# Two attention layers and two FFNs on eight cores: the late products of the first attention reordered, the second attention's keys stacked in six pieces, small products put between its row maxima

## The chip, the cores and the metric

The kernel runs on all 8 cores of one Trainium2 chip. Each core takes one of eight sequences and runs the same program; nothing passes between cores. The metric is the device time in microseconds of the slowest core, as the median of the runs. TensorE is called PE, VectorE DVE, ScalarE ACT, GpSimd POOL, and SyncE, which here only issues transfers, SP.

## The reference

Each core gets x of 256 tokens by 512 features and returns an array of that shape. Four layers follow each other, each as `x = layernorm(x + layer(x))`:

```
1. latent attention, 32 heads: low-rank q and kv, rotary part, an indexer that keeps
   128 keys of each query (causal), softmax, output product
2. FFN with 4-bit weights, 512 -> 1376 -> 512: silu(x Wg) * (x Wu), then Wd, in float16
3. grouped attention: 32 query heads in 8 groups of 4, head size 16, no mask:
   softmax(q k / 4) v, then Wo and a bias
4. linear layer with a LoRA part, each output column divided by its norm, times a magnitude
```

Layers 1, 3 and 4 are float32, so most products are done in two parts: a high part (a copy rounded to fp32r) and a low part (what is left), with three products hi·hi, hi·lo and lo·hi.

## The kernel before

The 256 tokens are two blocks t of 128 rows. A core has eight PSUM banks of 512 columns, called by number (`PS[:, n, :]`). There is no planner: every engine runs a program written out by hand, in order, and waits on semaphores. An instruction that waits therefore holds everything behind it on its engine.

**End of the first attention.** `STEPS` lists 16 steps (chunk of four heads c, block t), step 13 the last of block 0, step 15 the last of all. In round i of the main loop of `tensor_attention` PE makes the scores of step i, transposes the probabilities of step i-2, projects step i-5 into the accumulator of its block (`o_project`, six products of 512 columns) and, in odd rounds, multiplies two steps with the latents (`attend`). At the end, round 17 projects steps 12 and 13 and then attends steps 14 and 15; rounds 19 and 20 project 14 and 15. `heads_added(t)` on DVE then adds the accumulator to x and takes the statistics, POOL takes the power for the standard deviation (`gpsimd_rstd`), `normalise(t)` on DVE scales, `x1_transpose(t)` on PE transposes, and ACT and DVE write the block as two float16 parts (`x1_transposed`, x1h and x1l). Between them PE runs filler products (`tensor_occupy`). After `attention_done` the FFN starts: for each of 11 units m, `products` makes gate (kind 0) and up (kind 1), eight products of 256 columns each, into `y_bank`; POOL dequantises the down weights (`weight`, `weight_lo`).

**Second attention.** After the FFN's norm, PE transposes x (`x2_transpose`), then projects keys, queries and values (`project_k`, `project_q` for four groups g and two blocks, `project_v`), and between them the four products of the column norm of layer 4 (`column_norm`). ACT writes the high part of each (`k_parts`, `q_parts`), DVE the low one. Keys are written twice, once for each half of the heads, with the other half multiplied by zero (`hpar`). SP then stacks them: `ks` has, on partitions 0 to 31, 32 to 63 and 64 to 95, the parts hi, lo, hi of the keys, three transfers for each block; `qs` has hi, hi, lo of the queries, three transfers for each block and pair of groups (a unit). Every transfer of those goes to 32 partitions, in runs of 512 bytes.

From there the work runs in 16 slots i of four units. `row_maxima(i)` makes two products of 512 columns into the three banks `GS`; DVE takes the row maxima of each (`row_maximum`, L1617). After each unit of 4 slots `max_rows` transposes the maxima on PE, ACT and DVE split them (`mhi`, `mlo`), and SP writes them into rows 96 to 99 of `qs`, so that `transposed_scores(i)` (L783) gives scores with the maximum taken off; ACT exponentiates them (`exps`, L1216), and PE multiplies with the values (`g_attend`, L798). Row maxima run `AHEAD` = 8 slots ahead of the transposed scores. `spread_norm` (L697) stands after the seventh slot of row maxima. Output product, norm, the linear layer (`linear`, with `x3_hi` and `x3_lo`) and the last norm follow.

Of the kernel before, what the change touches and what calls it, by code (L numbers as in the profile page):

```python
# [7 lines left out]
F32 = mybir.dt.float32  # L8
# [4 lines left out]
F32R = mybir.dt.float32r  # L13
# [55 lines left out]
AHEAD = 8  # L69
# [22 lines left out]
def build_in(nc, ctx, a, out):  # L92
# [107 lines left out]
    hpar = sb(l1w, "hpar", [P, 2])  # L200
# [27 lines left out]
    khi = sb(gqa, "khi", [P, 2, S], F32R)  # L228
    klo = sb(gqa, "klo", [P, 2, S], F32R)
    qhi = sb(gqa, "qhi", [P, G, S], F32R)  # L230
    qlo = sb(gqa, "qlo", [P, G, S], F32R)
    v32 = sb(gqa, "v32", [P, 2, KVH, 32])
    qs = sb(gqa, "qs", [P, PAIRS, UNIT, 2, S], F32R)
# [10 lines left out]
    x3Th = sb(gqa, "x3Th", [P, KT, P], F32R)  # L244
    x3Tl = sb(gqa, "x3Tl", [P, KT, P], F32R)
# [10 lines left out]
    KB, VB, QBANKS, NORMB = 1, 5, (3, 6, 7, 4), 2  # L256
    SPREADB = 6
    LORAB = DB + 1
    XB = 2
# [36 lines left out]
    def unit_of(i):  # L296
        unit, p2 = divmod(i, UNIT)
        t, pair = divmod(unit, PAIRS)
        return unit, p2, slice(t * P, (t + 1) * P), pair
# [29 lines left out]
    def fold_o_bank(c, p):  # L329
        i = 2 * c + p + 1  # L330
        if i <= 2:
            return (PTB, ACCB + 1)[i - 1]
        return SPARE if i % 2 else QB
# [141 lines left out]

    def tensor_attention():
# [42 lines left out]
        def p_transpose(i):  # L519
# [6 lines left out]
            if j and i < N - 1:  # L526
                pe.wait_ge(sem("fold_o"), i + 1)
# [48 lines left out]
        def fold_o(i):  # L576
            c, p = divmod(i - 1, 2)
            if i <= 2:
                tensor_fold_o(c, p, [(sem("fold_q"), 2)])
            elif i % 2:  # L580
# [12 lines left out]
        for i in range(N + 5):  # L593
# [53 lines left out]
    def tensor_ffn():  # L647

        def products(m, kind):
            v = 2 * m + kind  # L650
            if v == 0:
                pe.wait_ge(sem("x1T"), NT)
# [28 lines left out]
    def tensor_gqa():  # L681

        def column_norm():
            pe.wait_ge(sem("norm_sums"), 3)
            pe.wait_ge(sem("ones"), 1)
            pe.wait_ge(sem("y_act"), 4 * FM)
            pe.wait_ge(sem("whole_sum"), 2 * FM)
            for j in range(KT):
                m = pe.matmul(PS[:, NORMB, j:j + 1], sq[:, 0, j * P:(j + 1) * P], ones[:, 0:1], start=True, stop=True)
            m.then_inc(sem("norm_ps"), 1)  # L690
# [21 lines left out]
        def project_k(t):  # L712
# [3 lines left out]
            if t:  # L716
                pe.wait_ge(sem("klo"), 2 * t)
# [17 lines left out]
        def project_v(t):  # L735
            cols = slice(t * P, (t + 1) * P)
            pe.wait_ge(sem("y16"), NT)
            for k in range(KT):
                m = pe.matmul(PS[:, VB, cols], x2T[:, k, cols], wkv[:, k, P:2 * P], start=(k == 0), stop=(k == KT - 1))
            if t == NT - 1:  # L740
                m.then_inc(sem("v_ps"), 1)

        def row_maxima(i):
            unit, p2, rows, pair = unit_of(i)
            if i == 0:
                for t in range(NT):
                    pe.wait_ge(sem(f"ks{t}"), 48)
                pe.wait_ge(sem("ccol"), 1)  # L750
                pe.wait_ge(sem("qlo"), G * (NT - 1) + 1)
            if p2 == 0:
                pe.wait_ge(sem(f"qs{unit}"), 48)
            for a_ in range(2):
                n = 2 * i + a_
                if n >= len(GS):
                    pe.wait_ge(sem("gmax"), n - len(GS) + 1)
                pe.matmul(PS[:, GS[n % len(GS)], :], qs[0:96, pair, p2, a_, rows],  # L758
                          ks[0:96, p2, :, :].rearrange("p a n -> p (a n)"), start=True, stop=True).then_inc(sem("gs"), 1)

# [10 lines left out]
        def transposed_scores(i):  # L771
            unit, p2, rows, pair = unit_of(i)
# [6 lines left out]
            for blk in range(2):  # L779
                if i >= 1:  # L780
                    pe.wait_ge(sem("gexp"), 2 * (i - 1) + blk + 1)
                for a_ in range(2):
                    m = pe.matmul(PS[:, GT[blk], a_ * S:(a_ + 1) * S], ks[0:100, p2, a_, blk * P:(blk + 1) * P],  # L783
                                  qs[0:100, pair, p2, :, rows], start=True, stop=True)
# [71 lines left out]
        def linear(t):  # L856
# [4 lines left out]
            for part in range(2):  # L861
                pe.wait_ge(sem("x3T"), 2 * t + part + 1)
                for k in range(2 * part, 2 * part + 2):
                    pe.matmul(bank, x3Th[:, k, :], Wfh[:, k, :], start=(k == 0), stop=False)
                    pe.matmul(bank, x3Th[:, k, :], Wfl[:, k, :], start=False, stop=False)
                    m = pe.matmul(bank, x3Tl[:, k, :], Wfh[:, k, :], start=False, stop=(k == KT - 1))
# [8 lines left out]
        tensor_occupy(10, PS[:, KB, :], inth[:, 0, 0:P], Wdh[:, 0, :])  # L875
        x2_transpose(0)
        project_k(0)
# [5 lines left out]
        column_norm()  # L883
# [3 lines left out]
        project_v(0)  # L887
        project_v(1)
        pe.wait_ge(sem("klo"), 2 * NT)
        tensor_occupy(3, PS[:, KB, S:2 * S], wq[:, 0, 0:P], x2T[:, 0, :])  # L890
        for i in range(AHEAD):
            row_maxima(i)
            if i == UNIT:
                max_rows(0)
            if i == UNIT + 2:
                spread_norm()
        for i in range(SLOTS):
# [3 lines left out]
            if n > UNIT and n <= SLOTS and n % UNIT == 0:  # L901
                max_rows(n // UNIT - 1)
# [194 lines left out]
    def scalar_ffn():  # L1097
# [42 lines left out]
        def key_ones():  # L1140
            act.wait_ge(sem("tables2"), 64)
# [19 lines left out]
    def scalar_gqa(inter_hi, y_half):  # L1161
# [21 lines left out]
        def q_parts(t, g):  # L1183
            cols = slice(t * P, (t + 1) * P)
            act.wait_ge(sem("q_ps"), G * t + g + 1)
            act.activation(qhi[:, g, cols], PS[:, QBANKS[g], cols], ACT.Copy, scale=float(HD ** -0.5)).then_inc(sem("qhi"), 1)
# [25 lines left out]
        def exps(i):  # L1212
            unit, p2, rows, pair = unit_of(i)
# [18 lines left out]
        def x3_hi(t):  # L1232
            if t >= 1:
                act.wait_ge(sem("lin"), t)
# [887 lines left out]
```

## Time and profile before

| | us |
|---|---|
| median of 3 runs (lowest to highest) | 311.49 (311.34 to 313.37) |
| the profiled execution's own time | 311.57 |
| its span, slowest core | 310.2 |
| spans of all cores | 305.6 to 310.2 |
| PE busy | 271.9 (88%) |
| DVE busy | 200.2 (65%) |
| ACT busy | 163.9 (53%) |
| POOL busy | 130.5 (42%) |

The span runs from the first to the last instruction of the slowest core; 1.4 us of the execution's time lie outside of it. Busy shares are averages over stages with different limits, and PE's includes filler products that compute nothing. The chain that ended last is PE for 51%, DVE 24%, ACT 10%, and "issue" for 9%, time in which the engine waited for nothing that the profile shows.

### The profile page before, as it was taken

How to read it: one execution, taken by the hardware profiler on the slowest of the kernel's cores; microseconds unless marked ns; L12 is line 12 of the kernel's file. 1: busy time of each engine (PE TensorE's matmuls, PEld its weight loads, DVE VectorE, ACT ScalarE, POOL GpSimd, SP SyncE). 2: the span in 40 equal slices, each digit the busy share in tenths (PEclk: the TensorE clock that was granted, in tenths of full speed). 3: DMA queues.
4: the chain of work that ended last, by engine and by line, in shares of the span. 5: the costliest groups of instructions: out<-in, count | busy, mean ns of one | idle time of the engine just before them, and what ended most of it. 6: DMA issues, size and time to landing. Idle time of an engine off the chain costs nothing.

```text
span 310.2 us, 4875 instructions; the slowest of 8 cores (305.6 to 310.2 us)
## 1 busy us (share of the span) xinstructions
PE 271.9 (88%) x1634; PEld 203.9 (66%) x1634; DVE 200.2 (65%) x529; ACT 163.9 (53%) x406; POOL 130.5 (42%) x118
## 2 busy tenths in 40 slices
PE   0999997878799999999998888998887989999983
PEld 0998997657396969677656555565665945645462
DVE  0005789968299999999652558675765358923564
ACT  1013454666975657574583348678772303886310
POOL 0001024966757264553242046675773307980001
PEclk9999999979799999999999997999999995999999
DMA  6999768998038759273700008600000892000001
GB/s 175 316 332 344 229 217 243 292 262 290 2 122 255 167 191 260 101 251 126 218 0 2 0 18 273 238 1 2 0 0 5 133 141 29 6 3 2 0 0 68
DMA packets 23336, 41.21 MB, mean 133 GB/s; under 512 B 2250, under 2 KB 11883, under 8 KB 22672
## 3 DMA queue, kind: packets, MB, share of 16 engines
q1 hardware_dynamic: 23124, 40.58, 45.3%
q10 hardware_dynamic: 188, 0.33, 0.4%
q8 instruction: 13, 0.21, 0.3%
q14 instruction: 11, 0.09, 0.1%
HBM read 37.92 MB, written 0.56 MB: 124 GB/s over the span
## 4 chain that ended last, share of the span: by engine, by line
PE 51%; DVE 24%; ACT 10%; issue 9%; POOL 3%; DMA 2%; DVEq 0%; ACTq 0%; POOLq 0%
PE PS L397 5%; PE PS L515 4%; DVE gmax L1617 4%; PE PS L471 3%; PE PS L798 2%; DVE acc L1329 2%; PE PS L730 2%; PE PS L530 2%; ACT prob L1046 2%; PE PS L545 2%; DMA XT<-in_xT 2%; DVE top L1327 2%; PE PS L783 2%; DVE prob L1463 2%; PE PS L461 2%
## 5 line engine op out<-in xcount | busy, mean ns | idle before, releaser
L1769 POOL TENSOR_TENSOR prob<-prob,rsum 128x512 f32<-128x512 f32 (+1 forms) x16 | 25.5, 1595 | 33.0 <-DVE rsum L1470 32.7
L1046 ACT ACTIVATE prob<-prob,nmax 128x128 f32<-128x128 f32 (+1 forms) x64 | 28.3, 444 | 12.3 <-DVE nmax L1463 12.3
L515 PE MATMUL PS<-kT,qT 128*128 128x128 f32 (+1 forms) x128 | 24.9, 337 | 4.8 <-POOL qT L1760 2.5
L515 PEld LDWEIGHTS PS<-kT,qT 128*128 128x128 f32 x128 | 19.3, 191 | 13.8 <-issue 12.6
L1760 POOL TENSOR_TENSOR qT<-r 64x512 f32<-64x512 f32 x16 | 20.4, 1275 | 13.7 <-DVE r L1451 12.5
L658 PE MATMUL PS<-x1h,ints 128*128 128x256 f16 x88 | 22.0, 286 | 4.7 <-ACT half L1112 2.1
L1054 ACT ACTIVATE pT<-PS 128x512 f32<-128x512 f32 (+1 forms) x16 | 12.9, 809 | 20.7 <-PE PS L530 20.6
L1617 DVE TENSOR_REDUCE gmax<-PS 128x2 f32<-128x512 f32 x32 | 19.7, 680 | 4.9 <-PE PS L758 4.8
L1725 POOL TENSOR_TENSOR rstd<-stat,minus_half 128x1 f32<-128x1 f32 x8 | 4.4, 552 | 41.8 <-DVE stat L1348 41.8
L659 PE MATMUL PS<-x1l,ints 128*128 128x256 f16 x88 | 21.9, 284 | 0.0
L471 PE MATMUL PS<-wt_o,wt_v 128*64 128x512 f32 x64 | 18.5, 654 | 2.5 <-issue 2.3
L1802 POOL TENSOR_TENSOR Wdl<-wtmp,Wdh 128x512 fp32r<-128x512 f32 x11 | 14.1, 1281 | 15.0 <-ACT Wdh L1101 15.0
L1463 DVE CUSTOM_DVE_ANT_0 prob<-PS,mask 128x128 f32<-128x128 f32 (+1 forms) x64 | 18.9, 351 | 0.1
L658 PEld LDWEIGHTS PS<-x1h,ints 128*128 128x128 f16 x88 | 8.9, 101 | 14.4 <-ACT half L1112 4.7
L1310 DVE TENSOR_TENSOR Wol<-PS,Woh 128x512 fp32r<-128x512 f32 x16 | 11.0, 687 | 9.1 <-ACT Woh L962 8.9
L397 PE MATMUL PS<-XT,wq_i 128*128 128x128 f32 x128 | 16.8, 296 | 0.0
L397 PEld LDWEIGHTS PS<-XT,wq_i 128*128 128x128 f32 x128 | 16.6, 213 | 0.1
L1730 POOL TENSOR_TENSOR Wql<-wt_pe,Wqh 128x512 fp32r<-128x512 f32 x8 | 10.2, 1278 | 13.9 <-ACT Wqh L954 13.8
L969 ACT ACTIVATE iqT<-PS 128x512 f32<-128x512 f32 x4 | 2.4, 597 | 24.8 <-PE PS L397 24.8
L563 PE MATMUL PS<-Woh,oTh 128*128 128x512 f32 x32 | 14.2, 442 | 1.4 <-DVE oTl L1476 1.4
L758 PE MATMUL PS<-ks,qs 96*128 96x512 f32 x32 | 13.7, 511 | 1.8 <-DVE gmax L1617 0.8
L461 PE MATMUL PS<-wt_k,wt_qn 128*128 128x64 f32 x128 | 15.1, 273 | 0.0
(213 smaller groups left out, 770.1 us busy)
## 6 DMA issues: line engine op xcount, KB each, us to landing
wt_o<-in_o_w SPq DMA_DIRECT2D x8, 1024.0 KB, 8.0
zrep<-zeros SPq DMA_DIRECT2D x11, 384.0 KB, 5.6
ints<-in_qpack SPq DMA_DIRECT2D x11, 384.0 KB, 7.4
wq_i<-in_wq_i SPq DMA_DIRECT2D x4, 1024.0 KB, 13.8
wt_qn<-in_qnT SPq DMA_DIRECT2D x8, 512.0 KB, 11.1
wt_pe<-in_q_pe_w SPq DMA_DIRECT2D x8, 256.0 KB, 10.7
gsc<-in_gsc SPq DMA_DIRECT2D x1, 1408.0 KB, 12.2
wt_k<-in_wkT SPq DMA_DIRECT2D x8, 128.0 KB, 10.0
```

The costliest lines, as they stand in the source:

```text
L397: m = pe.matmul(PS[:, 1 + n % 2, h * P:(h + 1) * P], wq_i[:, g, k, h * ID:(h + 1) * ID], XT[b % 2][:, k, P:S], start=(k == 0), stop=(k == ...
L461: m = pe.matmul(PS[:, fold_q_bank(c), n * KVR:(n + 1) * KVR], wt_qn[c % QRING][:, h, k * P:(k + 1) * P], wt_k[c % QRING][:, h, :], start=T ...
L471: m = pe.matmul(PS[h * KVR:(h + 1) * KVR, fold_o_bank(c, p), :], wt_v[c % 2][:, 2 * p + h, :], wt_o[c % 2][:, 2 * p + h, :], start=True, s ...
L515: m = pe.matmul(bank[:, h, 0:nk], qT[c % 3][:, h, j * P:(j + 1) * P], keys, start=True, stop=True)
L563: pe.matmul(bank, hi, Woh[w][:, q, :], start=(c == 0 and q == 0), stop=False)
L658: pe.matmul(y_bank(v, k), w, x1h[:, k, :], start=True, stop=False)
L659: mm = pe.matmul(y_bank(v, k), w, x1l[:, k, :], start=False, stop=True)
L1046: ins = act.activation(p, p, ACT.Exp, bias=nmax[i % 3][:, h:h + 1], scale=-1.0, accum_out=psum_[i % 3][:, h:h + 1])
L1463: ins = dve.tensor_tensor_reduce(prob[i % 3][:, h, 0:nk], bank[:, h, 0:nk], mask, -QSCALE, 3.0e38, ALU.add, ALU.min, nmax[i % 3][:, h:h + 1])
L1617: dve.tensor_reduce(gmax[unit % 2][:, :, p2, a_], PS[:, GS[n % len(GS)], :].rearrange("p (h n) -> p h n", h=2), AX.X, ALU.max, negate=True ...
L1760: pool.tensor_tensor(qT[p % 3][KVR:P, 2 * hp:2 * hp + 2, :], r1[u % 2][KVR:P], r2[u % 2][KVR:P], ALU.subtract if u < SWAPPED else ALU.add) ...
L1769: pool.tensor_tensor(p, p, rsum[i % 3][:].unsqueeze(2).broadcast_to([P, HC, nk]), ALU.mult).then_inc(sem("prob"), 1)
```

## The change

The first attention: round 17 projects step 13 and round 18 step 12 (the other way round, and the second after `attend`), and `heads_added(0)` waits for 13 projections instead of 14. The output fold of step 15 gets another bank. The transposes of x1 go to banks 4 and 5 instead of 2 and 3; DVE writes x1l of block 0 before it normalises block 1; PE makes unit 0's gate and up products of block 0 (128 columns) before and after `x1_transpose(1)`, and those of block 1 where all of them stood.

The second attention: keys are written once (`khi`, `klo` without `hpar`); POOL zeroes `ks` early in the FFN; six transfers, each of all 256 tokens to 16 partitions, put each half where it belongs. The query arrays are laid out so that a transfer has runs of 1024 bytes. The four high-part transfers of block 0's queries are issued by ACT. The column norm's four products, the eight of `project_v` and two fillers stand one by one behind the row maxima's products; `AHEAD` is 7; `max_rows` stands after the first product of a slot on PE and between the two on DVE. The last linear layer's x3 parts get an array for each block. Filler counts change: 10 to 13 and 3 new before `project_k(0)`, 3 to 8 before the row maxima.

```diff
-AHEAD = 8
+AHEAD = 7
-    KB, VB, QBANKS, NORMB = 1, 5, (3, 6, 7, 4), 2
+    KB, VB, QBANKS, NORMB = 1, 5, (3, 6, 7, 4), 7
-    XB = 2
+    XB = 4
...
+    def tensor_unit0(kind, t):
+        pe.wait_ge(sem("x1T"), t + 1)
+        cols = slice(t * P, (t + 1) * P)
+        for k in range(KT):
+            w = ints[:, 0, kind, k * P:(k + 1) * P]
+            pe.matmul(y_bank(kind, k)[:, cols], w, x1h[:, k, cols], start=True, stop=False)
+            m = pe.matmul(y_bank(kind, k)[:, cols], w, x1l[:, k, cols], start=False, stop=True)
+            if t == NT - 1 and k % 2:
+                m.then_inc(sem("y"), 1)
...
-            if i >= 5 and i != N + 2:
-                o_project(i - 5)
-            if i == N + 1:
-                o_project(N - 3)
+            if i >= 5:
+                o_project({N + 1: N - 3, N + 2: N - 4}.get(i, i - 5))
...
         x1_transpose(0)
-        tensor_occupy(8, PS[:, SB_ + 1, :], oTh[0][:, 0, 0, :], Woh[0][:, 0, :])
+        tensor_occupy(8, PS[:, SPARE, :], oTh[0][:, 0, 0, :], Woh[0][:, 0, :])
+        pe.wait_ge(sem("acc"), NT)
+        pe.wait_ge(sem("diff"), 1)
+        tensor_unit0(0, 0)
         x1_transpose(1)
-        tensor_occupy(5, PS[:, SB_ + 1, :], oTh[0][:, 0, 0, :], Woh[0][:, 0, :])
+        tensor_unit0(1, 0)
+        tensor_occupy(3, PS[:, SPARE, :], oTh[0][:, 0, 0, :], Woh[0][:, 0, :])
...
+            if m == 0:
+                tensor_unit0(kind, NT - 1)
+                return
...
+        def between_row_maxima(n):
+            if n < KT:
+                column_norm(n)
+            elif n < 3 * KT:
+                project_v(*divmod(n - KT, KT))
+            elif n < 2 * AHEAD:
+                tensor_occupy(1, PS[:, NORMB, :], ks[0:96, 0, 0, 0:P], ks[0:96, 0, :, :].rearrange("p a n -> p (a n)"))
...
+                if n == 2 * UNIT:
+                    max_rows(0)
+                elif a_ == 0 and i >= 2 * UNIT and i % UNIT == 0:
+                    max_rows(i // UNIT - 1)
+                between_row_maxima(n)
...
-            for a_ in range(2):
-                act.activation(khi[:, a_, cols], PS[:, KB, cols], ACT.Copy, scale=hpar[:, a_:a_ + 1]).then_inc(sem("khi"), 1)
+            act.activation(khi[:, cols], PS[:, KB, cols], ACT.Copy).then_inc(sem("khi"), 1)
...
+        def stack_queries(pair):
+            act.wait_ge(sem("qhi"), 2 * pair + 2)
+            for n in range(2):
+                act.dma_start(qs[32 * n:32 * n + 32, pair, 0].rearrange("p h g n -> p h (g n)").bitcast(F32),
+                              qhi[:, 0, 2 * pair:2 * pair + 2].rearrange("p g n -> p (g n)").bitcast(F32)).then_inc(sem(f"qs{pair}"), 16)
...
         q_parts(0, 1)
-        column_norm()
+        stack_queries(0)
         q_parts(0, 2)
         q_parts(0, 3)
-        for g in range(G):
+        q_parts(1, 0)
+        stack_queries(1)
+        for g in range(1, G):
             q_parts(1, g)
-        v_parts()
+        column_norm()
         max_rows(0)
         output_weights_hi()
+        v_parts()
         norm_spread()
...
+        x1_transposed(0)
         normalise(1)
-        for t in range(NT):
-            x1_transposed(t)
+        x1_transposed(1)
...
         weight(0)
+        pool.memset(ks[0:96].bitcast(F32), 0.0).then_inc(sem("ks_zero"), 1)
...
+        def key_part(n, part):
+            for a_ in range(2):
+                sync.dma_start(ks[32 * n + HD * a_:32 * n + HD * (a_ + 1), :, a_, :].bitcast(F32),
+                               part[HALF * a_:HALF * (a_ + 1), :].bitcast(F32)).then_inc(sem("ks"), 16)
+        def stack_keys():
+            sync.wait_ge(sem("ks_zero"), 1)
+            sync.wait_ge(sem("khi"), NT)
+            key_part(0, khi)
+            sync.wait_ge(sem("klo"), NT)
+            key_part(1, klo)
+            key_part(2, khi)
...
-        stack_keys(0)
+        stack_keys()
         stack_queries(0, 0)
-        stack_keys(1)
         stack_queries(0, 1)
```

## Rows read from the trace of the kernel before

**Rows 1.** Chain of waits, end of the projections: start us, us, what.
```profile
250.66 0.57 issue
```

**Rows 2.** Timeline, attention's end: start us, us, engine, line, operation, count, [idle, releaser].
```profile
167.50 0.48 PE L563 MATMUL PS<-Woh,oTh 128*128 128x512 f32 x1
...
170.48 1.95 PE L545 MATMUL PS<-pT,latk 128*64 128x256 f32 x16
...
173.85 0.50 PE L563 MATMUL PS<-Woh,oTh 128*128 128x512 f32 x1 [1.42 <-DVE oTl L1476]
...
179.44 0.55 DVE L1490 TENSOR_SCALAR X<-X,mv,rstd 128x512 f32<-128x512 f32 x1 [0.68 <-POOL rstd L1725]
...
180.05 0.66 PE L572 MATMUL PS<-ident,X 128*128 128x128 f32 x4 [0.83 <-DVE X L1490]
...
181.37 0.69 DVE L1498 SCALAR_TENSOR_TENSOR x1l<-PS,x1h 128x512 f16<-128x512 f32 x1 [0.78 <-ACT x1h L1065]
...
182.27 0.27 PE L658 MATMUL PS<-x1h,ints 128*128 128x256 f16 x1 [0.40 <-DVE x1l L1498]
...
182.38 0.27 PE L659 MATMUL PS<-x1l,ints 128*128 128x256 f16 x1
```

**Rows 3.** Timeline, ACT's key parts and SP's key transfers; SPq is SP issuing.
```profile
240.31 2.07 SPq L1980 DMA_DIRECT2D ks<-khi  x1
240.46 0.62 ACT L1173 ACTIVATE khi<-PS,hpar 128x128 fp32r<-128x128 f32 x2 [0.69 <-PE PS L719]
...
245.75 0.62 SPq L1980 DMA_DIRECT2D ks<-khi  x1
```

**Rows 4.** DMA view of 245.76 to 246.36 (transfer, count, KB, us to landing); tile ks.
```profile
ks<-khi SPq DMA_DIRECT2D x1, 128.0 KB, 5.4
...
DMA to landing us min/median/max: 3.7/5.0/5.4
```

**Rows 5.** Windows: stretch, length, engines' busy us (count), granted clock, DMA share, GB/s.
```profile
190.00:194.00 4.00, 4.00 (x20) 2.70 (x19) 3.43 (x10) 3.55 (x9) 2.77 (x3) 0.58 0.98 292
...
246.00:256.00 10.00, 8.54 (x46) 5.86 (x44) 5.14 (x11) 1.04 (x4) 0.14 (x1) 0.98 1.24 141
251.00:254.00 3.00, 2.26 (x6) 1.05 (x6) 2.26 (x4) 0.00 (x0) 0.00 (x0) 1.00 1.24 142
254.00:258.00 4.00, 3.62 (x8) 1.56 (x7) 3.80 (x8) 0.89 (x3) 0.00 (x0) 0.69 1.05 122
258.00:262.00 4.00, 3.72 (x13) 3.16 (x13) 2.77 (x6) 1.98 (x4) 3.96 (x4) 0.50 0.02 4
```

**Rows 6.** Timeline, projections' end, row maxima and transposed scores; columns as in Rows 2.
```profile
242.05 0.95 PE L689 MATMUL PS<-ones,sq 128*128 128x1 f32 x8
...
247.41 1.95 PE L739 MATMUL PS<-wkv,x2T 128*128 128x128 f32 x16
...
249.19 1.46 PE L375 MATMUL PS<-x2T,wq 128*128 128x256 f32 x6
...
251.74 5.47 DVE L1617 TENSOR_REDUCE gmax<-PS 128x2 f32<-128x512 f32 x9 [3.53 <-PE PS L758]
...
259.53 1.91 PE L697 MATMUL PS<-cdiag,ones 128*128 128x128 f32 x8
...
261.91 2.48 DVE L1617 TENSOR_REDUCE gmax<-PS 128x2 f32<-128x512 f32 x4 [1.23 <-PE PS L758]
...
263.97 4.67 ACT L1216 ACTIVATE ints<-PS 128x512 f32<-128x512 f32 x8
...
273.59 0.70 PE L783 MATMUL PS<-qs,ks 100*128 100x256 f32 x4
```

**Rows 7.** DMA view of 258 to 260: busy tenths of 40 slices of 0.05 us.
```profile
DMA  0000000000000000000000111110000000001101
```

**Rows 8.** Timeline: a POOL memset; page's costliest groups: POOL's low parts, idle before.
```profile
237.21 0.30 POOL L1830 MEMSET v<- 128x240 f32 x1
L1802 POOL TENSOR_TENSOR Wdl<-wtmp,Wdh 128x512 fp32r<-128x512 f32 x11 | 14.1, 1281 | 15.0 <-ACT Wdh L1101 15.0
```

More of the change, by code:

```diff
@@ L298, in unit_of @@
         t, pair = divmod(unit, PAIRS)
-        return unit, p2, slice(t * P, (t + 1) * P), pair
+        return unit, p2, t, pair
     DOWN_LAG = 3
@@ L332, in fold_o_bank @@
             return (PTB, ACCB + 1)[i - 1]
+        if i == N - 1:
+            return SB_
         return SPARE if i % 2 else QB
@@ L525, in p_transpose @@
                 pe.wait_ge(sem("fold_o"), 1)
-            if j and i < N - 1:
+            if j and i < N - 2:
                 pe.wait_ge(sem("fold_o"), i + 1)
@@ L681, in tensor_gqa, with column_norm @@
     def tensor_gqa():
[L683 to L690, printed above, removed]
+        def column_norm(j):
+            if j == 0:
+                pe.wait_ge(sem("norm_sums"), 3)
+                pe.wait_ge(sem("ones"), 1)
+                pe.wait_ge(sem("qlo"), G * (NT - 1) + QBANKS.index(NORMB) + 1)
+            m = pe.matmul(PS[:, NORMB, j:j + 1], sq[:, 0, j * P:(j + 1) * P], ones[:, 0:1], start=True, stop=True)
+            if j == KT - 1:
+                m.then_inc(sem("norm_ps"), 1)
         def spread_norm():
@@ L732, in project_q, with project_v @@
             m.then_inc(sem("q_ps"), 1)
-        def project_v(t):
+        def project_v(t, k):
             cols = slice(t * P, (t + 1) * P)
[L737 to L740, printed above, removed]
+            if k == 0:
+                pe.wait_ge(sem("y16"), NT)
+            m = pe.matmul(PS[:, VB, cols], x2T[:, k, cols], wkv[:, k, P:2 * P], start=(k == 0), stop=(k == KT - 1))
+            if t == NT - 1 and k == KT - 1:
                 m.then_inc(sem("v_ps"), 1)
+        def between_row_maxima(n):
[5 more added lines that the diff above has]
+                tensor_occupy(1, PS[:, NORMB, :], ks[0:96, 0, 0, 0:P], ks[0:96, 0, :, :].rearrange("p a n -> p (a n)"))
         def row_maxima(i):
-            unit, p2, rows, pair = unit_of(i)
+            unit, p2, t, pair = unit_of(i)
             if i == 0:
-                for t in range(NT):
-                    pe.wait_ge(sem(f"ks{t}"), 48)
-                pe.wait_ge(sem("ccol"), 1)
+                pe.wait_ge(sem("ks"), 96)
+                pe.wait_ge(sem("ks_zero"), 1)
                 pe.wait_ge(sem("qlo"), G * (NT - 1) + 1)
@@ L771, in transposed_scores @@
         def transposed_scores(i):
-            unit, p2, rows, pair = unit_of(i)
+            unit, p2, t, pair = unit_of(i)
             if p2 == 0:
@@ L783, in transposed_scores @@
                     m = pe.matmul(PS[:, GT[blk], a_ * S:(a_ + 1) * S], ks[0:100, p2, a_, blk * P:(blk + 1) * P],
-                                  qs[0:100, pair, p2, :, rows], start=True, stop=True)
+                                  qs[0:100, pair, t, p2, :, :], start=True, stop=True)
                 m.then_inc(sem("gst"), 1)
@@ L886, in tensor_gqa @@
             project_q(1, g)
[L887 to L890, printed above, removed]
+        pe.wait_ge(sem("klo"), NT)
+        tensor_occupy(8, PS[:, KB, S:2 * S], wq[:, 0, 0:P], x2T[:, 0, :])
         for i in range(AHEAD):
             row_maxima(i)
[L893 to L896, printed above, removed]
+        spread_norm()
         for i in range(SLOTS):
@@ L900, in tensor_gqa @@
                 row_maxima(n)
-            if n > UNIT and n <= SLOTS and n % UNIT == 0:
-                max_rows(n // UNIT - 1)
+            elif n == SLOTS:
+                max_rows(NT * PAIRS - 1)
             transposed_scores(i)
@@ L1212, in exps @@
         def exps(i):
-            unit, p2, rows, pair = unit_of(i)
+            unit, p2, t, pair = unit_of(i)
             for blk in range(2):
```

85 lines of the change are left out of this document (39 added, 46 removed).

## The prediction, made before the change was run

> **What bounds the kernel now.** I read the page first: PE is busy for 88% of the span, so its order decides, but a share over the whole span does not tell what one stage is worth. I then read the chain of waits, which shows where the change bites, and the timelines of the two places that it touches.
>
> The first place is the attention's end. PE projects steps 12 and 13 from 167.50, and only then attends steps 14 and 15, at 170.48 [rows 2]. What is to be seen is the hole: PE stands idle for 1.42 us before 173.85, until DVE has the low part of the last attended steps, while work that needed no waiting (step 12) was done before it. From 173.85 to the first FFN product at 182.27 everything is one chain through PE, DVE, POOL, ACT and DVE.
>
> The second is the start of the row maxima. The chain has 0.57 us of "issue" that ends at 251.2 [rows 1]: PE has run out of fillers (they end at 250.65) and waits for something that no row names. The DMA view names it: SP's last key transfer starts at 245.75 [rows 3] and lands 5.4 us later [rows 4], at 251.15. So transfers set the start of the row maxima, and fillers and `project_v` only fill the time before it. The windows say why it takes so long: 246 to 256 has the DMA engines full, yet at 141 GB/s [rows 5].
>
> From there DVE's row maxima and then ACT's exponentials set the pace: nine maxima take 5.47 us, 0.61 each, and eight exponentials 4.67, 0.58 each [rows 6]. The windows show the granted clock going from full to half in this stage (1.00, 0.69, 0.50): in 251 to 254 PE had six products, waiting for DVE before each [rows 5]. At half clock `spread_norm` runs from 259.53 to 261.44, and DVE stands idle for 1.23 us before 261.91 [rows 6].
>
> **The change, part by part.**
>
> *Attention's end.* Six products of `o_project(12)` move from before `attend` into the hole. The twelve took 3.0 us (167.50 to 170.48), so six are 1.5; the hole is 1.42 [rows 2]. `attend` then waits for ACT's copy, 0.1 of which I leave uncovered. Everything from `attend` to `normalise(1)` is 1.4 earlier; block 0's add is too, so DVE's order (add, low part, normalise) keeps its spacing. x1l of block 0, 0.69 us, goes into the 0.68 that DVE waits for POOL before `normalise(1)` [rows 2]: nothing. Added on PE: block 0's gate products before `x1_transpose(1)`. Eight products; 256 columns come every 0.11 us [rows 2], so 128 cost 0.06 to 0.11 each, 0.5 to 0.9 in all. They start when x1l(0) ends, 0.55 before the transposes are ready (`normalise(1)`), so 0 to 0.35 is late; I take 0.2, the middle. The first gate half after x1l(1) is then four products of 128 columns instead of 256, which gives back 0 to 0.2; I take 0.1. Sum: -1.3 (between -1.6 and -1.0). The other fold bank frees a transpose that then waits for the probabilities of step 15 all the same: nothing.
>
> *POOL's zeroing.* 2048 elements a partition; 240 took 0.30 [rows 8], so 2.6 at most. It stands ahead of `weight(1)`. POOL is idle for 15.0 us before its eleven low parts, 1.4 per unit [rows 8], and ACT's copy of unit 1 comes two units after; I cost it at nothing. Without that slack it would be 2.6.
>
> *FFN.* Everything shifts with its start. The two filler edits at its end lie in waits for DVE's norm: nothing.
>
> *The row maxima's start.* PE loses the column norm (0.8; 0.95 with the drain) and `project_v` (1.95) ahead of it, and gets five more fillers. A filler is two records and six records take 1.46, so five are 2.4. PE is thus ready 0.2 to 0.5 before the old 250.65, at about 250.4 [rows 6]. The transfers: all wait for the second high key part, which ends at 240.8 (one of two copies in 0.62 [rows 3]). The six key pieces and pair 0's low queries are SP's, every 0.66 us: the last is issued at 244.8. ACT issues two pieces of pair 0 and two of pair 1, 0.62 each by SP's rows. That delays `q_parts` behind them by 1.3 twice; PE's block 1 queries need those banks only two projections later. One issue took SP 2.07 us [rows 3]; even that leaves PE free. Landing: 5.4 after issue gives 250.2, PE's own end. Bounds: PE's 250.4 below; above, each of the 11 pieces as dear as a transfer of 128 KB at 141 GB/s, 0.93 [rows 5]: 240.9 for the first issue, 3.7 for the landing of a transfer with nothing before it [rows 4] and 10 x 0.93 give 253.9. I take 250.5, nearest to the measured landing: -0.7 (between -0.8 and +2.7). By the Trainium skill, "SBUF — State Buffer", section "Door 1: The DMA port swizzle", a transfer's rate goes with the ports that its partitions reach, four for 16 partitions and eight for 32. By that rule a key piece of half the bytes takes as long as a whole one did, and the sum's start would be the upper bound.
>
> *Row maxima to transposed scores.* Before: first maximum's product at 251.22, exponentials at 263.97, 12.75 later [rows 1, 6]. After, from the same start: eight maxima end at 5.4 (0.5 + 8 x 0.61); `max_rows(0)` and its ACT and DVE parts put the tenth maximum at 6.5, as before. Each product now has a small one behind it, 0.12 to 0.24 (1.95 for eight of `project_v`), so PE needs at most 0.45 for each and stays ahead of DVE's 0.61. If the clock stays full, `spread_norm` costs what equal records cost there: eight of 1.95/16, 0.97 instead of 1.57 between its neighbours, and starts at 8.2 behind a filler; it ends at 9.2, when DVE still has the fourteenth maximum. DVE's hole of 1.23 is gone. Slot 7's two products follow at once, and the transposed scores, with AHEAD 7, stand behind them instead of behind slot 8 and its `max_rows(1)`: at 9.7. They need the rows of maxima; those transfers still move data at 260.0 [rows 7], 8.8 after the start, so about 9.2. Exponentials at 10.2: 2.6 earlier. DVE has 18 maxima left (11.0 with two low parts), ends at 21.2 and lets PE reach slot 8's transposed scores at about 19.8, where ACT's eight slots of 1.17 also end; before it was 273.59, 22.4 after the start [rows 6]. I take -2.5. If the clock falls as before, the hole stays and it is -1.9; if the rows of maxima land as late as a key transfer, 1.3 less. Bounds: -2.9 to -1.2.
>
> *After it* PE is the bound through values, norms and the linear layer, and nothing changes there; the second x3 array takes away a wait that ends before its data: nothing.
>
> **Sum.** -1.3 - 0.7 - 2.5 = -4.5 on 311.57, the execution's own time, which is 0.1 over the median: 307.0 against 311.49.
>
> **Rivals.** *Transfers late* (the upper bound above). For it: the engines are full at 141 GB/s, and the pieces grow no fewer. Against it: runs are twice as long and the zeros are gone, so fewer bytes pass. The start is 2.7 later instead of 0.7 earlier: 307.0 + 3.4 = 310.4, and 311.0 if the clock falls after the pause.
>
> *The clock.* No row shows that the small products hold it. It falls anyway (0.6 lost), and one more stretch in the FFN like 190 to 194 at 0.58 [rows 5], where PE was busy throughout, takes between nothing and 0.42 x 4 = 1.7, since PE pauses there at other moments; with 0.9, the middle, 308.5. For it: the drop at 190 stands in the FFN's first units, which the change starts differently.
>
> *Slower: narrow pieces.* Place: the six key pieces. They read from 64 partitions instead of 128 and write to 16 instead of 32. If both sides halve the rate, a piece costs twice 0.93. Then 253.9 + 6 x 0.93 = 259.5, 8.3 later, and with the clock lost too, 8.3 - 1.3 - 1.9 = +5.1: 316.6. It decides from a start 3.2 later, 1.0 us a piece. For it, only that such transfers are not in the trace; against it, that SP's issue spacing of 0.66 leaves little queue.
>
> **Numbers.** Forecast 0.60, transfers late 0.17, clock 0.17, narrow pieces 0.06. A measurement of this kernel tells about 1% from no change, so faster means under 308.4. That takes 0.57 of the forecast's 0.60 and 0.09 of the clock's: 0.66. Within 1%: 0.28, mostly the late transfers. Slower: 0.06. The range is 305.4, where every lower bound holds and the half clock at 190 also goes away, to 310.6, which takes in the late transfers with the clock held.
>
> **What would show it.** Right: `attend` at about 169.1 and the first FFN product near 181.0; the row maxima 0.7 less after the FFN than shift alone gives, about 249.2 on the new axis; granted clock 1.00 through them; exponentials 10.2 after the first of their products; no DVE hole around `spread_norm`. Wrong: a chain that shows "issue" of over 1 us before the row maxima; a clock of 0.5 in them; PE waiting for `cdiag` or for the rows of maxima before the transposed scores.

## The result and the profile after

The changed kernel takes 307.58 us (307.01 to 307.68), the kernel before 311.72 beside it (311.34 to 313.37): ratio 0.9863, 95% interval 0.9831 to 0.9895. The profiled execution took 307.54; its slowest core is core 0 with a span of 306.22, where it was core 6 with 310.17. PE is busy for 271.0 us (88%), DVE 199.8, ACT 163.1, POOL 132.4. Times and ratios here and below leave out a few executions that ran 4 to 7% longer with one or both dies at a lower clock.

I split both traces by the same marks: the last attend, the first gate copy, the first transpose of x2, the first product of the row maxima, the first exponential, the first linear product, the end. The table has medians over the eight cores and, in the last two columns, the slowest cores of the two executions.

| stretch | before | after | core 6 before | core 0 after |
|---|---|---|---|---|
| start to last attend | | | 172.05 | 170.63 |
| last attend to first gate copy | 10.95 | 10.73 | 10.93 | 10.72 |
| FFN, to the transposes of x2 | 51.10 | 51.09 | 51.97 | 51.10 |
| to the first row maximum's product | 16.39 | 15.88 | 16.27 | 16.30 |
| to the first exponential | 12.76 | 9.95 | 12.75 | 9.95 |
| to the first linear product | 33.32 | 33.96 | 33.28 | 33.97 |
| to the end | 12.92 | 13.58 | 12.92 | 13.55 |

Start to attend differs by 4 us between the cores of one execution, so there I use a distance inside the stretch: from the start of the first of the two late projections (12 and 13) to that of step 14's, 6.35 before and 4.95 after.

Timeline of core 0 after, the attention's end (columns as in [rows 2]):

```profile
169.06 1.95 PE L557 MATMUL PS<-pT,latk 128*64 128x256 f32 x16
...
170.94 0.50 PE L575 MATMUL PS<-Woh,oTh 128*128 128x512 f32 x1
...
172.43 0.50 PE L575 MATMUL PS<-Woh,oTh 128*128 128x512 f32 x1
...
177.26 0.68 DVE L1533 SCALAR_TENSOR_TENSOR x1l<-PS,x1h 128x512 f16<-128x512 f32 x1
...
178.03 0.55 DVE L1525 TENSOR_SCALAR X<-X,mv,rstd 128x512 f32<-128x512 f32 x1
178.09 0.22 PE L482 MATMUL PS<-x1h,ints 128*128 128x128 f16 x1 [0.30 <-DVE x1l L1533]
...
178.63 0.66 PE L584 MATMUL PS<-ident,X 128*128 128x128 f32 x4
...
180.85 0.22 PE L482 MATMUL PS<-x1h,ints 128*128 128x128 f16 x1 [0.37 <-DVE x1l L1533]
```

The difference of 1.40 agrees with the marks of this timeline, all 1.42 earlier than in [rows 2], the first FFN product too. Step 12 (170.94) now fills the hole. x1l of block 0 lies in DVE's wait. The early products start every 0.055, and the transposes follow the normalised block by 0.60, as before 0.61. ACT's first gate copy gains 0.2 more, since only four products of 128 columns stand ahead of it.

Timeline of core 0 after, projections' end and row maxima:

```profile
244.02 3.62 PE L376 MATMUL PS<-x2T,wq 128*128 128x256 f32 x16
248.75 0.47 PE L782 MATMUL PS<-ks,qs 96*128 96x512 f32 x1 [1.11 <-DMA qs<-qlo]
...
249.26 5.47 DVE L1650 TENSOR_REDUCE gmax<-PS 128x2 f32<-128x512 f32 x9 [4.44 <-PE PS L782]
...
256.90 1.06 PE L714 MATMUL PS<-cdiag,ones 128*128 128x128 f32 x8
...
258.23 1.89 DVE L1650 TENSOR_REDUCE gmax<-PS 128x2 f32<-128x512 f32 x3 [0.16 <-PE PS L782]
258.70 1.09 ACT L1247 ACTIVATE ints<-PS 128x512 f32<-128x512 f32 x2
...
268.76 0.89 PE L812 MATMUL PS<-qs,ks 100*128 100x256 f32 x4
```

PE waits 1.11 for the low queries, with its fillers done at 247.64. Then `spread_norm` takes 1.06 instead of 1.91, DVE's hole is 0.16 instead of 1.23, and the transposed scores of slot 8 stand 20.0 after the start instead of 22.4 ([rows 6]). Windows of the same core (columns as in [rows 5]):

```profile
190.00:194.00 4.00, 3.79 (x22) 2.19 (x23) 3.08 (x8) 3.10 (x10) 2.77 (x3) 1.00 1.05 386
...
249.00:256.00 7.00, 6.37 (x38) 5.27 (x38) 6.67 (x12) 1.67 (x5) 3.27 (x7) 1.00 0.71 90
256.00:260.00 4.00, 3.56 (x23) 2.81 (x23) 3.84 (x7) 2.91 (x7) 4.00 (x4) 1.00 0.03 8
```

The granted clock is 1.00 (2.4 GHz) where [rows 5] has 0.58, and 0.69 and 0.50, that is stretches at 1.2 GHz.

### The profile page after: what moved, and what is told of

Same layout as the page of the kernel before. It is cut to its first block, busy times and chain, and to the rows that moved or that the text cites. A ratio compares the mean times of both kernels' runs of the same rounds, so it can differ in the third digit from the quotient of the medians.

```text
span 306.2 us, 4937 instructions; the slowest of 8 cores (301.8 to 306.2 us)
## 1 busy us (share of the span) xinstructions
PE 271.0 (88%) x1666; PEld 205.3 (67%) x1666; DVE 199.8 (65%) x527; ACT 163.1 (53%) x404; POOL 132.4 (43%) x119
## 4 chain that ended last, share of the span: by engine, by line
PE 49%; DVE 25%; ACT 10%; issue 7%; DMA 4%; POOL 3%; SPq 1%; DVEq 0%; ACTq 0%; POOLq 0%
PE PS L398 5%; PE PS L527 4%; DVE gmax L1650 3%; PE PS L472 3%; PE PS L557 3%; PE PS L827 3%; DVE acc L1364 2%; PE PS L542 2%; ACT prob L1070 2%; DMA XT<-in_xT 2%; PE PS L812 2%; DMA qs<-qlo 2%; DVE top L1362 2%; DVE prob L1498 2%; PE PS L462 2%
## 5 line engine op out<-in xcount | busy, mean ns | idle before, releaser
L1794 POOL TENSOR_TENSOR qT<-r 64x512 f32<-64x512 f32 x16 | 20.4, 1275 | 13.7 <-DVE r L1486 12.5
L675 PE MATMUL PS<-x1h,ints 128*128 128x256 f16 x80 | 19.1, 276 | 5.2 <-DVE gate L1592 2.5
L472 PE MATMUL PS<-wt_o,wt_v 128*64 128x512 f32 x64 | 19.3, 679 | 2.4 <-issue 2.1
L676 PE MATMUL PS<-x1l,ints 128*128 128x256 f16 x80 | 18.9, 273 | 0.0
L675 PEld LDWEIGHTS PS<-x1h,ints 128*128 128x128 f16 x80 | 7.8, 97 | 14.9 <-ACT half L1136 5.5
L398 PEld LDWEIGHTS PS<-XT,wq_i 128*128 128x128 f32 x128 | 16.7, 214 | 0.1
L1764 POOL TENSOR_TENSOR Wql<-wt_pe,Wqh 128x512 fp32r<-128x512 f32 x8 | 10.2, 1279 | 13.9 <-ACT Wqh L978 13.8
L462 PEld LDWEIGHTS PS<-wt_k,wt_qn 128*128 128x128 f32 x128 | 15.0, 192 | 0.3 <-issue 0.2
L1339 DVE TENSOR_TENSOR ints<-ints,zrep 128x1536 f16<-128x1536 uint16 x11 | 14.8, 1350 | 0.4
```

Source lines behind the costliest of these rows:

```text
L398: m = pe.matmul(PS[:, 1 + n % 2, h * P:(h + 1) * P], wq_i[:, g, k, h * ID:(h + 1) * ID], XT[b % 2][:, k, P:S], start=(k == 0), stop=(k == ...
L462: m = pe.matmul(PS[:, fold_q_bank(c), n * KVR:(n + 1) * KVR], wt_qn[c % QRING][:, h, k * P:(k + 1) * P], wt_k[c % QRING][:, h, :], start=T ...
L472: m = pe.matmul(PS[h * KVR:(h + 1) * KVR, fold_o_bank(c, p), :], wt_v[c % 2][:, 2 * p + h, :], wt_o[c % 2][:, 2 * p + h, :], start=True, s ...
L675: pe.matmul(y_bank(v, k), w, x1h[:, k, :], start=True, stop=False)
L676: mm = pe.matmul(y_bank(v, k), w, x1l[:, k, :], start=False, stop=True)
L1339: dve.tensor_tensor(ints[:, m].rearrange("p k n -> p (k n)"), packed, zrep[m % ZRING][:], ALU.subtract).then_inc(sem("diff"), 1)
```

## The experiments

Stretches are medians over the eight cores of one execution; "rm" is the first row maximum's product. All kernels but e1 and e10 start from the changed one.

| | time | ratio to before | x2 to rm | rm to exp | rm to linear | linear to end |
|---|---|---|---|---|---|---|
| before | | | 16.39 | 12.76 | 46.07 | 12.92 |
| after | 307.58 | 0.9863 | 15.88 | 9.95 | 43.90 | 13.58 |
| e1 | 310.57 | 0.9970 (0.9947 to 0.9994) | 16.21 | 12.74 | 46.10 | 12.91 |
| e2 | 308.49 | 0.9902 (0.9878 to 0.9925) | 15.68 | 11.36 | 45.14 | 13.48 |
| e3 | 308.20 | 0.9898 (0.9874 to 0.9921) | 15.89 | 11.36 | 44.92 | 13.57 |
| e4 | 307.54 | 0.9870 (0.9848 to 0.9893) | 14.73 | 10.51 | 44.47 | 13.71 |
| e5 | 307.20 | 0.9840 (0.9794 to 0.9887) | 15.36 | 10.07 | 44.01 | 13.62 |
| e6 | 306.98 | 0.9840 (0.9799 to 0.9881) | 15.88 | 9.96 | 43.92 | 12.93 |
| e7 | 305.55 | 0.9804 (0.9769 to 0.9839) | 14.73 | 9.95 | 43.91 | 12.93 |
| e8 | 308.91 | 0.9909 (0.9876 to 0.9943) | 17.42 | 10.33 | 44.27 | 13.70 |
| e9 | 304.81 | 0.9782 (0.9757 to 0.9806) | 13.96 | 9.95 | 43.90 | 12.93 |
| e10 | 311.56 | 0.9985 (0.9959 to 1.0011) | 16.39 | 13.02 | 47.33 | 12.91 |
| e11 | 307.44 | 0.9871 (0.9842 to 0.9901) | 14.72 | 9.62 | 45.26 | 12.94 |
| e12 | 308.78 | 0.9930 (0.9905 to 0.9955) | 16.71 | 9.96 | 43.92 | 13.59 |

### e1 and e10: the first attention alone

e1 is the kernel before with all edits of the first attention and of unit 0; e10 has this alone:

```diff
-            if i >= 5 and i != N + 2:
-                o_project(i - 5)
-            if i == N + 1:
-                o_project(N - 3)
+            if i >= 5:
+                o_project({N + 1: N - 3, N + 2: N - 4}.get(i, i - 5))
-            dve.wait_ge(sem("oproj"), (N - 2, N)[t])
+            dve.wait_ge(sem("oproj"), (N - 3, N)[t])
```

> The kernel before with the edits of the first attention and of unit 0 of the FFN alone; everything from the FFN's second unit on as before. The parts add up: from the last attend to the first gate copy the stage ends 1.4 to 1.6 us earlier on every core, the stages from the FFN on keep their lengths, and the time is 1.5 under the kernel before, about 310.1. Rival, the FFN or the key transfers give it back: the attention's end is as early, but the FFN or the start of the row maxima is longer by as much, and the time is that of the kernel before, 311.6. On the side: if the half clock at 190 to 194 of the kernel before hangs on how the FFN starts, no core shows it here; if it is chance, it may stand on any core.

> The kernel before with the order of the last projections alone (step 13 in round 17, step 12 behind the last attends, DVE's first add after 13 projections). Theory: PE's hole of 1.42 ahead of step 14's projection is filled but for 0.1, the stretch from the last attend to the first gate copy keeps its 10.95 (10.73 with the early products of unit 0, e1), and all of the 1.4 arrives: 310.2. Rival, the early products carry a good part of the gain: the last attend is not earlier against the scores ahead of it, or the stretch behind it grows, and the time is 311 or more.

From the late projections' start to step 14's both take 4.95 to 4.96, like the changed kernel. The order alone is thus worth 1.4 in this stretch; the early products are worth 0.22 (attend to gate copy 10.94 in e10, 10.73 in e1). The times did not follow in full: 0.9 less in e1 (0.2 to 1.7), and in e10 between 1.3 less and 0.3 more, so that the expected 1.4 lies just outside. e10's trace shows where it went (windows of its slowest core, core 3):

```profile
253.00:258.00 5.00, 4.56 (x9) 2.23 (x10) 4.80 (x9) 2.11 (x5) 1.18 (x1) 0.55 0.71 81
258.00:262.00 4.00, 4.00 (x13) 2.87 (x13) 2.77 (x6) 0.83 (x2) 4.00 (x5) 0.50 0.01 3
262.00:267.00 5.00, 5.00 (x19) 4.41 (x19) 3.94 (x7) 2.99 (x7) 5.00 (x5) 0.50 0.02 7
```

Half clock lasts some 13.7 us here, against 6.8 on the slowest core before, and row maxima to linear take 47.50 on this core instead of 46.03: that cancels what the order gave. The table's medians, 46.07 and 47.33, hide a split. Half clock of 10 us or more, with 47.1 or more to the linear layer, stands on three of eight cores before (spans of 305.6 to 308.0, so they did not set the time), on three in e1 and on six in e10. As e1's attention ends at least as early as e10's, the earlier arrival by itself does not explain the six; why they are so many stays open.

### e2 and e5: what keeps the clock

e2 puts the column norm and `project_v` ahead of the row maxima again, with 3 fillers; e5 is e2 with a filler product behind each of the first 14 row maxima's products:

```diff
@@ row_maxima, e2 @@
-                between_row_maxima(n)
@@ between_row_maxima, e5 @@
+            if n < 2 * AHEAD:
+                tensor_occupy(1, PS[:, 7, :], ks[0:96, 0, 0, 0:P], ks[0:96, 0, :, :].rearrange("p a n -> p (a n)"))
```

> The changed kernel with the column norm's four products and the eight of project_v ahead of the row maxima again, 3 fillers instead of 8 there, and nothing between the row maxima. PE gets 2.75 us of work and loses 2.3 of fillers, so it is ready about 0.5 later, still ahead of the last query transfer: the start stays. Theory one, the small products hold the clock: the granted clock falls to half in the row maxima, spread_norm takes 1.6 to 1.9 instead of 1.06, DVE stands idle behind it again, and the first product to the first exponential takes 10.6 to 11.2 instead of 9.95; time 308.3 to 308.8. Theory two, it is the order alone (AHEAD and the place of max_rows): the clock stays or its fall costs nothing, 9.95 stays and the time is that of the changed kernel, 307.6.

> The kernel of e2 (column norm and project_v ahead of the row maxima) with one filler product of 512 columns behind each of the first 14 row maxima's products. Theory one, work between the row maxima keeps the clock, whatever it is: granted clock 1.00 there, spread_norm 1.06, the first product to the first exponential 9.95 to 10.1 instead of the 11.36 of e2, and the time about 1.2 under e2's, 307.3 to 307.8. Theory two, e2 lost its time by the work that it puts ahead: the first product to the first exponential stays at 11.3 and the time at 308.5.

Theory one held both times. In e2 all eight cores have 6.8 us of half clock that begin 3.2 to 4.8 after the first product, also the four that had no pause ahead of it. Windows, then timeline, of core 5 of e2:

```profile
252.00:256.00 4.00, 3.66 (x8) 1.56 (x8) 3.83 (x8) 1.31 (x4) 0.39 (x1) 0.50 0.62 83
```

```profile
257.11 1.90 PE L715 MATMUL PS<-cdiag,ones 128*128 128x128 f32 x8
...
259.27 1.89 DVE L1656 TENSOR_REDUCE gmax<-PS 128x2 f32<-128x512 f32 x3 [1.02 <-PE PS L784]
```

`spread_norm` is at 1.90 again, with DVE's hole behind it. In e5 nothing useful stands between the row maxima, the same work stands ahead of them, and the clock is full there on every core. Windows of its core 6:

```profile
252.00:256.00 4.00, 3.37 (x14) 2.03 (x13) 3.93 (x9) 1.23 (x4) 0.30 (x1) 1.00 0.78 97
```

So it is activity between the products that keeps it, worth 1.1 to 1.2 in the stretch from the row maxima to the linear layer.

### e3 and e11: how far ahead

`AHEAD` is 8 in e3, and 6 in e11 (which is e7 below but for that).

> The changed kernel with AHEAD 8: one slot of row maxima more ahead of the first transposed scores. Theory one, the exponentials' pace follows their start: the first exponential is 1.2 us later (two maxima of 0.61), the ninth slot's 0.8 to 1.2, and the time is 308.4 to 308.8. Theory two, DVE's maxima set the middle of the stage: the first exponential is 1.2 later, but the ninth slot's is where it was, and the time is 307.6.

> e7 with AHEAD 6. Theory one, the stage goes on following the place of the transposed scores: the first exponential another 1.2 us earlier (8.75 after the first row maximum's product instead of 9.95), the time 304.5. Theory two, the transfers of the first maxima's rows are next: in e7 they land 0.45 ahead of the first transposed scores, so the gain ends at about 0.45 and PE waits for them, 9.5 and 305.1. Theory three, DVE's maxima set the middle of the stage: the exponentials start earlier but the linear layer does not, 305.6.

e3: the first exponential 1.4 later, 1.0 of it left at the linear layer, 0.6 in the time, at full clock. With e2's 1.2 that makes up the 2.2 by which this stretch fell from before to after. e11 missed all three forecasts: 1.9 slower than e7. PE's waits on DMA in its timeline (core 5):

```profile
256.53 0.74 PE L812 MATMUL PS<-qs,ks 100*128 100x256 f32 x4 [0.34 <-DMA qs<-mlo]
...
262.52 0.74 PE L812 MATMUL PS<-qs,ks 100*128 100x256 f32 x4 [0.73 <-DMA qs<-mlo]
...
268.50 0.74 PE L812 MATMUL PS<-qs,ks 100*128 100x256 f32 x4 [0.72 <-DMA qs<-mlo]
```

Theory two named the right wait, but I took it for the first unit's alone; it comes back with later units, and each time DVE, behind PE, stands idle too. 7 is the best of the three.

### e4, e7, e9: the transfers ahead of the row maxima

e4 has the query transfers of block 0 all from SP, in the order of need, and 4 fillers; e7 is e4 with 6 fillers and e6's memset; e9 gives ACT the third key part, with 5 fillers:

```diff
@@ ACT, e4 @@
-        stack_queries(0)
-        stack_queries(1)
@@ SP, e4 @@
-                if t == 0 and name == "qhi":
-                    continue
@@ SP, e9 @@
-            key_part(2, khi)
@@ ACT, e9 @@
         k_parts(1)
+        third_key_part()
```

> The changed kernel with the four high-part query transfers of block 0 issued by SP in the order in which they are needed (none by ACT), and 4 fillers instead of 8 ahead of the row maxima. Theory one, the DMA engines are the bound: pair 1's two transfers of 128 KB, which ACT issued at 241.5 and which landed at 246.2 and 247.7, no longer go ahead of pair 0's low queries (landed at 248.6); at some 135 GB/s that is 1.9 us, so the row maxima start 1.5 to 1.9 earlier, later units' queries still come in time, and the time is 305.7 to 306.1. Theory two, one queue by itself moves less than two do: pair 0's low queries land no earlier, and the time is 307.6 or more.

> e4 (block 0's query transfers all by SP, in the order of need) with 6 fillers instead of 4 ahead of the row maxima, and POOL's memset in eight as in e6. In e4 pair 0's low queries landed 1.5 us earlier, but PE stood idle for 1.2 to 1.3 us before the row maxima, and on six of eight cores the granted clock was half in them. Theory one, the pause is what dropped the clock: two fillers more leave a pause of about 0.3, the start is as early as in e4 (14.7 us after the transposes of x2 instead of 15.9), the clock stays full, 9.95 to the first exponential, and the time is 1.1 under the changed kernel's, with the end's 0.65 about 305.8. Theory two, the clock falls for another reason: 10.5 to 11.6 to the first exponential on most cores, and with the end's 0.65 about 306.9.

> e7 with the third key part's two transfers issued by ACT right behind the second block's high part, and 5 fillers instead of 6. In e7 the six key pieces land every 0.62 to 0.65 us, SP's issue time, while their packets take 44 ns against 115 in the queries that follow: there the issue is the bound, not the engines. Theory one, issue-bound: two pieces fewer on SP bring pair 0's low queries 0.6 to 1.2 forward, the row maxima start 0.5 to 1.0 earlier (13.7 to 14.2 after the transposes of x2 instead of 14.7), and the time is that of e7 less 0.5 to 1.0, 304.6 to 305.1. Theory two, the narrow pieces are near their own rate (64 KB in 0.63 is 104 GB/s), or ACT's issues hold up q_parts by as much: the start stays within 0.2 and so does the time, 305.6.

In the changed kernel, core 0, the key pieces had landed by 246.7. Pair 0's low queries, issued at 242.28, landed at 248.6, after pair 1's two transfers from ACT (246.2 and 247.7). The DMA view of 237 to 252 there:

```profile
qs<-qhi ACTq DMA_DIRECT2D x4, 128.0 KB, 4.6
qs<-qlo SPq DMA_DIRECT2D x4, 128.0 KB, 6.9
```

In e4 the start is 1.15 earlier, but half was lost to the clock. Timeline and windows of its core 6:

```profile
247.12 0.47 PE L782 MATMUL PS<-ks,qs 96*128 96x512 f32 x1 [1.27 <-DMA qs<-qlo]
```

```profile
248.20:251.00 2.80, 2.80 (x11) 2.41 (x11) 2.63 (x5) 0.17 (x1) 1.01 (x1) 0.50 1.13 140
```

After pauses of 1.24 to 1.34 six of eight cores fell to half clock; the other two kept it after 1.22 and 1.23, as did the changed kernel's even cores after 0.94 to 1.11. e7's two more fillers leave pauses of 0.33 to 0.43, the start is the same, and no core falls. Timeline of its core 3:

```profile
248.09 0.47 PE L782 MATMUL PS<-ks,qs 96*128 96x512 f32 x1 [0.36 <-DMA qs<-qlo]
```

e9 gains another 0.77: the first four key pieces land every 0.42 to 0.50 instead of 0.63. The Trainium skill, "Trainium Kernel Development and Optimization", section "Key Constraints", says that all queues share the same 16 DMA engines and interleave, and that issuing from several only saves issue time. The traces agree: ACT's issues saved time for keys (the 0.77 here), where the issue was the bound, and cost it for queries (the 1.15 of e4), where the engines were. At 304.81 e9 is the fastest kernel here, 2.2% under before (1.9 to 2.4).

### e8: keys with zeros

```diff
+            sync.dma_start(ks[32 * n:32 * n + 32].rearrange("p h a n -> p (h a) n").bitcast(F32),
+                           part[:].bitcast(F32)).then_inc(sem("ks"), 16)
```

Three transfers of 256 KB, half of each zeros, replace the six pieces; ACT and DVE write the keys' parts as before.

> The changed kernel with the keys' parts written twice, the other half zeroed by hpar, as in the kernel before, and stacked by three transfers of all 256 tokens to 32 partitions (256 KB each) instead of six of 64 KB to 16 partitions. Theory one, bytes count: 384 KB more at some 135 GB/s are 2.8 us, and the row maxima start 2 to 2.8 later, 18 to 18.7 after the transposes of x2 instead of 15.9; time 309.6 to 310.4, and up to 1.2 more if the clock falls after the pause. Theory two, narrow pieces go at half the rate: three wide transfers of twice the bytes take as long as the six, the start stays at 15.9 and the time at 307.6.

Neither: the start is 1.5 later, not 2 to 2.8 and not where it was. The DMA view, then the timeline, of its core 5:

```profile
ks<-khi SPq DMA_DIRECT2D x2, 256.0 KB, 6.6
```

```profile
249.94 0.47 PE L783 MATMUL PS<-ks,qs 96*128 96x512 f32 x1 [2.19 <-DMA qs<-qlo]
```

I had counted only the keys. SP has three issues fewer, so pair 0's low queries now go ahead of pair 1's high ones: 768 KB of keys and 384 of queries stand in front of the start, against 384 and 640, 128 KB more. At 138 GB/s that is 0.95. Another 0.35 is the first issue, which stands 6.21 after the transposes of x2 instead of 5.87 on every core, as SP now waits for two copies of the high part; 0.2 stays open. After pauses of 2.2 all eight cores then had 3.4 us of half clock, and the stretch to the linear layer took 0.4 more.

### e6: the end

```diff
-        pool.memset(ks[0:96].bitcast(F32), 0.0).then_inc(sem("ks_zero"), 1)
+        for p2 in range(UNIT):
+            for a_ in range(2):
+                z = pool.memset(ks[0:96, p2, a_, :].bitcast(F32), 0.0)
+        z.then_inc(sem("ks_zero"), 1)
```

> The changed kernel with POOL's one memset of the keys cut into eight, so that POOL's program has seven instructions more and nothing else changes. From the first linear product to the end of the span the changed kernel takes 0.65 more than the kernel before (13.57 against 12.92), and in it an instruction-load packet of 8192 bytes starts 1.5 to 1.9 us before the end, on one of the DMA engines that the last store uses; in the kernel before that packet comes 1.2 after the end. Theory one, it is POOL's program that is loaded: seven instructions more move the packet well ahead of the store, the stretch is 12.9 again, and the time is 306.8 to 307.1. Theory two, it is another engine's program or the store itself: packet and stretch stay, 307.6.

Theory one, exactly. In the changed kernel the packet of instructions starts 1.5 to 1.9 us before the end on every core; on core 0 it runs from 1.68 to 1.00 before the end, and then eight packets of the store follow one by one, 0.08 apart, when all others have landed. In e6 none starts in the last 8 us. The DMA views of the last store, of the changed kernel and then of e6 (transfer, count, KB, us to landing; q14 is a queue of instruction loads):

```profile
q14 instruction: 1, 0.01, 1.0%
...
out_x<-X SPq DMA_DIRECT2D x1, 256.0 KB, 2.6
```

```profile
out_x<-X SPq DMA_DIRECT2D x1, 256.0 KB, 2.0
```

### e12: the fillers at the FFN's end

```diff
-        tensor_occupy(13, PS[:, KB, :], inth[:, 0, 0:P], Wdh[:, 0, :])
+        tensor_occupy(10, PS[:, KB, :], inth[:, 0, 0:P], Wdh[:, 0, :])
         x2_transpose(0)
-        tensor_occupy(3, PS[:, KB, :], inth[:, 0, 0:P], Wdh[:, 0, :])
```

> The changed kernel with the fillers of the FFN's end as they were: 10 instead of 13 ahead of the first transpose of x2, none instead of 3 behind it. In the kernel before PE paused there for 0.95 and 0.78, and on four of eight cores the granted clock was half in the following projections (0.51 at 234 to 237 of core 1), where the stretch from the transposes to the row maxima took 16.4 to 17.0 instead of 16.0; in the changed kernel the pauses are 0.26 and less and no core shows that. Theory one, the fillers hold the clock there: without them some cores show a half-clock stretch at 229 to 235 again, their stretch to the row maxima is 0.3 to 1.0 longer, and the time is 307.6 to 308.6. Theory two, the fillers are worth nothing and the half clock there hung on something else: no core shows it, 15.9 stays, 307.6.

Theory one, a little over its dear end: 1.2 slower than the changed kernel by the medians, 2.1 by the ratios. Timeline and windows of its core 3:

```profile
233.07 0.66 PE L724 MATMUL PS<-ident,X 128*128 128x128 f32 x4 [0.95 <-DVE X L1675]
234.50 1.23 PE L736 MATMUL PS<-x2T,wkv 128*128 128x128 f32 x8 [0.78 <-ACT x2T L1189]
```

```profile
235.40:238.80 3.40, 3.10 (x16) 2.81 (x15) 0.85 (x2) 0.88 (x2) 0.29 (x2) 0.50 0.00 0
```

Five of eight cores fall to half clock behind these pauses and need 16.7 to 17.3 to the row maxima; the other three need 16.1 to 16.2. Those three had the same pauses, and in the kernel before, with the same pauses on all cores, three fell there (not four, as expected above). What picks the cores stays open.

## Why the prediction was right or wrong

The forecast was 4.5 less; the two profiled executions differ by 4.03. Between the slowest cores: -1.63 up to the gate copy, -0.87 in the FFN, +0.03 to the row maxima, -2.11 from there to the linear layer, +0.63 at the end, and 0.08 less outside the span. The total stood near the forecast in part by luck. The attention's end gave 0.3 more than its term and the FFN 0.87 that the sum had at nothing; the row maxima's start gave 0.7 less, the stretch behind it 0.4 less, and the end took 0.6. Without the FFN's 0.87, which the change is not shown to have caused, these two cores differ by 3.2.

**Attention's end**, -1.3 forecast, -1.63 measured: the order as worked out, `attend` at 169.06. Mis-sized were the early products, 0.2 late by the sum and not late at all, and the first gate half, 0.1 by the sum and 0.2 measured. What the prediction had not seen is that alone this gain may not reach the time: e1 shows 0.9 of it, e10 nothing clear of noise, with more half clock behind it.

**POOL's zeroing**: 1.80, below the bound of 2.6, and the FFN kept 51.09. Its price came elsewhere: the end grew by 0.65, because with one more instruction on POOL a load packet came into a DMA engine in front of the last store's packets (e6). "After it nothing" failed there.

**FFN**: nothing, as the median says. On the slowest core 0.87 went with the half clock at 190 [rows 5], which the range's lower end had and the sum not. It stood on two cores before and on none of any other profiled execution; why stays open, so that this gain was luck. "The two filler edits: nothing" was wrong: e12 prices them at 1.2 or more. The cover named was DVE's norm, but what the fillers held was the clock behind it.

**The row maxima's start**, -0.7: +0.03 on the profiled core, -0.5 in the median, where by e12 the fillers alone give 0.8, so that the rest was a loss of 0.3. That median is no core's own: the four even cores took 16.12 to 16.30, the four odd ones 15.30 to 15.63. PE was ready a little earlier than forecast, at 250.1 on the axis of before (2.5 later), where the forecast's own terms give 250.15 to 250.3 and not 250.4, and the last issue stood at 244.8, as forecast. The landing failed: 6.3 after issue instead of 5.4 (5.5 to 5.8 on the odd cores), since pair 1's 256 KB from ACT went beside it; in e4, without them, all eight cores start at 14.68 to 14.80. A sign that was named for being wrong did show: PE waited 1.11 ahead of the row maxima, though for the low queries by name and not as "issue", and the clock stayed full. I had counted ACT's issues for the time that they hold ACT, not for what they do to SP's queue.

**Row maxima to transposed scores**, -2.5: -2.4 at slot 8, exponentials 9.95 after the start (10.2), clock full, no hole. The clock's part was put at 0.6 and is 1.2; the rest, AHEAD's, is 1.0 (e2, e3). Behind slot 8 the stretch lost 0.25, which the sum had at nothing; in e3, with AHEAD 8, it lost about 0.05.

**Rivals.** Transfers late did not come: the start was 0.7 behind the forecast, not 3.4. Of the two arguments against it, longer runs did not raise the rate: in full engines packets of 512 bytes took 68 ns (median) before and those of 1024 bytes 126, both at some 140 GB/s. That left fewer bytes (e8). The 16-partition pieces were not slow: their packets of 1024 bytes took 46 ns (median) where nothing ran beside them (e7), and 126 in the queries to 32 partitions behind. By the port rule of the Trainium skill ("SBUF — State Buffer", "Door 1: The DMA port swizzle") the start would have been the upper bound, 253.9, which the trace contradicts with 251.25 on the same axis. The pieces moved 64 KB in 0.63, SP's issue time, and in 0.42 to 0.50 from two queues (e9); whether ports would bind below that no run here shows. Narrow pieces falls with it. The clock was a real danger with the wrong cover: it is held, and at two places, by the small products (e5) and by the fillers (e12).

## What to carry to other kernels

Price a filler or a moved product by the granted clock of the stretch behind it, not only by the wait that it fills: here it was worth about 1.2 us at each of two places. With full DMA engines, issue transfers in the order in which they are needed, and use a second queue only where the issue itself is the bound. Compare the landing of the last store and the instruction-load packets around it when a program grows by even one instruction.

## What the runs showed of the hardware that was not expected

One POOL instruction more cost 0.65 us at the end, where the engines' work takes as long as before (12.93 in e6, 12.92 before), by a packet of 8192 bytes that took 0.5 to 0.75 in front of packets of the last store. Every profiled kernel with the one memset has it there on all eight cores; those without the memset, or with eight, have the last store landing 2.0 to 2.2 after issue. No run takes out the one instruction alone. Packets of 1024 bytes took 46 ns with the engines 36% busy (240.5 to 244.5 on core 3 of e7) and 126 with them full (246 to 250), at 141 GB/s in all; what limits them there is open.
